# A two-layer graph network on one core: work by pairs of groups, weights through Ln and Exp, and a new order on every engine

## What was changed

- Two groups make a pair. TensorE does eight products for a pair into two banks of a ring of three pairs, and ScalarE evicts both banks in one instruction. The ring of h has eight pairs, and h is made three pairs ahead.
- GpSimd's operations are placed in windows: before each it waits until VectorE has made the h tiles of a given pair, after which VectorE takes statistics.
- The weights come from Ln and Exp on ScalarE (one table set, loaded once by hand) and one Newton step on GpSimd, the last product of which is taken together with the adjacency. VectorE's seed is gone.
- The normalised x1 is made by VectorE in one operation instead of two by GpSimd.
- The order on GpSimd is new: degree and support inputs of the next graph come ahead of the variance of the last half. TensorE's support product stands after pair 3 (group 7) instead of group 4.
- Inputs go through a ring of four slots. The blank graphs are gone; the first and last iterations are written out by themselves.
- The small PSUM tiles uvp and wsp are gone; their results share misc.

The core of the diff:

```diff
     UNITS = 4
     VUNITS = 2
     GROUPS = N // UNITS
+    PAIRS = GROUPS // 2
+    HALFP = PAIRS // 2
     COLG = 4
-    STEPS = GROUPS // COLG
     HALF = GROUPS // 2
-    LEAD = 6
+    HSTEPS = HALF // COLG
+    HALFN = HALF * UNITS
+    LEAD = 3
     HRING = 8
-    EARLY = 8
+    EARLY = 4
+    RING = 3
+    TURN = [p % RING for p in range(PAIRS - 1)] + [1]
+    SLOTS = 4
     BANK = 512
-    RING = 4
-    HSTEPS = STEPS // 2
-    BURST_B = 12
-    BURST_A = 28
...
+    PE_SUPPORT = 3
+    PE_LINEAR = 5
+    PE_HALF1 = 7
+    PE_TRANSPOSE = 9
+    PE_PROJECT = 10
+    PE_HALF0 = 14
...
-        ring = pb("ring", [128, RING, BANK])
+        ring = pb("ring", [128, 2 * RING, BANK])
-        uvp = pb("uvp", [128, 4, 128])
-        wsp = pb("wsp", [128, BANK])
...
+            def window(s, p):
+                wait_apart(gp, h_dve, (s - 1) * PAIRS + (LEAD + p + 1))
+            def degree(s, at):
                 gp.wait_ge(rsum_ready, s)
-                gp.tensor_tensor(deg[:, 0:1], rsum[:, ds(s, 1)], selfeps[:, :], ALU.add).then_inc(deg_ready, 1)
+                gp.tensor_tensor(deg[:, 0:1], rsum[:, ds(at, 1)], selfeps[:, :], ALU.add).then_inc(deg_ready, 1)
                 gp.wait_ge(deg_ready, s)
                 gp.tensor_tensor(deg[:, 1:2], deg[:, 0:1], neghalf[:, :], ALU.pow).then_inc(dis_ready, 1)
+            def scale_x(s, at):
+                gp.tensor_tensor(ahat_t[:, :].unsqueeze(1), adjt[:, ds(at, 1), :], ident[:, :].unsqueeze(1), ALU.add).then_inc(ahat_ready, 1)
                 gp.wait_ge(dis_ready, s)
-                gp.tensor_tensor(xs[:, :].unsqueeze(1), nodes[:, ds(s, 1), :], deg[:, 1:2].unsqueeze(1).broadcast_to([N, 1, F]), ALU.mult).then_inc(xs_ready, 1)
-                gp.tensor_tensor(ahat_t[:, :].unsqueeze(1), adjt[:, ds(s, 1), :], ident[:, :].unsqueeze(1), ALU.add).then_inc(ahat_ready, 1)
...
+            def raw_variance(s, half):
+                wait_apart(gp, a_stat, (s - 1) * PAIRS + (half + 1) * HALFP)
+                n0 = half * HALFN
+                gp.tensor_scalar(sq[:, :], st[:, n0:n0 + HALFN, 1], b2len[:, 2:3], sums[:, 3:4], ALU.mult, ALU.add).then_inc(sq_ready, 1)
+                wait_apart(gp, sq_ready, half_no(s, half))
+                gp.tensor_tensor(var_raw[:, :], sq[:, :], st[:, n0:n0 + HALFN, 2], ALU.add).then_inc(raw_ready, 1)
+            def variance(s, half):
+                wait_apart(gp, raw_ready, half_no(s, half))
                 gp.tensor_scalar(var[:, :], var_raw[:, :], 1.0 / HID, EPS, ALU.mult, ALU.max).then_inc(var_ready, 1)
...
+            def newton(s, half):
+                k = half_no(s, half)
+                gp.wait_ge(y0_ready, k)
+                gp.tensor_tensor(nw[:, 0, :], y0[:, :], var[:, :], ALU.mult).then_inc(nw_q, 1)
+                gp.wait_ge(nw_q, k)
+                gp.tensor_tensor(nw[:, 1, :], nw[:, 0, :], y0[:, :], ALU.mult).then_inc(nw_r, 1)
+                wait_apart(gp, nw_r, k)
+                gp.tensor_scalar(nw[:, 2, :], nw[:, 1, :], -0.5, 1.5, ALU.mult, ALU.add).then_inc(nw_c, 1)
+            def weights(s, half, at):
+                k = half_no(s, half)
+                C = HALF // COLG
+                n0 = half * C * UNITS
+                adj_v = adjt[:, ds(at, 1), :].rearrange("p o (q r) -> p (o q) r", q=COLG)[:, :, n0:n0 + C * UNITS]
+                gp.tensor_tensor(nw[:, 3, :].rearrange("p (c q e) -> p q c e", q=COLG, e=UNITS), adj_v.rearrange("p q (c e) -> p q c e", e=UNITS),
+                                 y0[:, :].rearrange("p (c q e) -> p q c e", q=COLG, e=UNITS), ALU.mult).then_inc(nw_w, 1)
+                gp.wait_ge(nw_w, k)
+                gp.wait_ge(nw_c, k)
+                z_v = z[:, ZW * half * HALF:ZW * (half + 1) * HALF].rearrange("p (g r) -> p g r", r=ZW)[:, :, ZP:ZW]
+                gp.tensor_tensor(z_v, nw[:, 3, :].rearrange("p (g e) -> p g e", e=UNITS),
+                                 nw[:, 2, :].rearrange("p (g e) -> p g e", e=UNITS), ALU.mult).then_inc(w_ready, 1)
+            def weights_by_node(s, half):
+                C = HALF // COLG
+                    after_earlier(gp, wsum_made, s - 1)
+                gp.tensor_tensor(wn[:, :, half * C:(half + 1) * C, :], nw[:, 3, :].rearrange("p (c q e) -> p q c e", q=COLG, e=UNITS),
+                                 nw[:, 2, :].rearrange("p (c q e) -> p q c e", q=COLG, e=UNITS), ALU.mult).then_inc(wn_ready, 1)
...
+            def iteration(s, first, last):
+                here = slot(gp, s)
+                if not last:
+                    ahead = slot(gp, s + 1)
+                    window(s, 0)
+                    degree(s + 1, ahead)
+                    window(s, 1)
+                    scale_x(s + 1, ahead)
+                if not first:
+                    back = slot(gp, s + (SLOTS - 1))
+                    window(s, 2)
+                    raw_variance(s - 1, 1)
+                    window(s, 3)
+                    variance(s - 1, 1)
+                    scale_beta(s - 1, back)
+                    window(s, 5)
+                    newton(s - 1, 1)
+                    window(s, 6)
+                    weights(s - 1, 1, back)
+                    weights_by_node(s - 1, 1)
+                if not last:
+                    window(s, 7)
+                    layer0_rstd(s + 1)
+                window(s, 9)
+                if not first:
+                    scale_b2(s - 1)
+                raw_variance(s, 0)
+                window(s, 10)
+                variance(s, 0)
+                window(s, 11)
+                if not last:
+                    keep_x1(s + 1, ahead)
+                window(s, 12)
+                newton(s, 0)
+                if not last:
+                    window(s, 13)
+                weights(s, 0, here)
+                weights_by_node(s, 0)
+                if not first:
+                    if not last:
+                        window(s, 14)
+                    combine(s - 1, back)
+                    if not last:
+                        window(s, 15)
+                    finish(s - 1, back)
...
+            def make_x1(s):
+                ve.wait_ge(l0_rstd, s)
+                ve.tensor_scalar(x1s[:, :], l0[:, 1, :], l0mv[:, 0:1], l0rs[:, 1:2], ALU.subtract, ALU.mult).then_inc(x1_ready, 1)
...
-            def move_a(g, base, s):
-                if g % COLG == 0:
-                    ac.wait_ge(contracted, (s - 1) * STEPS + (g // COLG + 1))
-                ac.wait_ge(a_made, base + (g + 1))
-                ac.activation(a[:, g, :].rearrange("p (b w e) -> p b e w", b=2, e=2),
-                              ring[:, g % RING, :].rearrange("p (b e w) -> p b e w", b=2, e=2), ACT.Copy).then_inc(a_moved, 1)
-            def move_uv(s, copy):
-                ac.wait_ge(uv_made, s)
-                ac.activation(uv[:, copy, 0, :], uvp[:, 0, :], ACT.Identity, bias=b1c[:, :]).then_inc(u_moved, 1)
-                ac.activation(uv[:, copy, 1, :], uvp[:, 1, :], ACT.Copy).then_inc(uv_late if copy else uv_moved, 1)
+            def move_a(s, p, base):
+                if p % HALFP == 0:
+                    after_earlier(ac, contracted, half_no(s - 1, p // HALFP))
+                ac.wait_ge(a_made, base + (p + 1))
+                r = 2 * TURN[p]
+                ac.activation(a[:, 2 * p:2 * p + 2, :].rearrange("p g x -> p (g x)").rearrange("p (c w e) -> p c e w", c=4, e=2),
+                              ring[:, r:r + 2, :].rearrange("p r x -> p (r x)").rearrange("p (c e w) -> p c e w", c=4, e=2),
+                              ACT.Copy).then_inc(a_moved, 1)
...
+            def log_variance(s, half):
+                k = half_no(s, half)
+                ac.wait_ge(var_ready, k)
+                ac.activation(lnv[:, :], var[:, :], ACT.Ln).then_inc(ln_ready, 1)
+            def inverse_root(s, half):
+                k = half_no(s, half)
+                ac.wait_ge(ln_ready, k)
+                ac.activation(y0[:, :], lnv[:, :], ACT.Exp, scale=-0.5).then_inc(y0_ready, 1)
+            def iteration(s, first, last):
+                base = (s - 1) * PAIRS if isinstance(s, int) else ac.snap((s - 1) * PAIRS)
+                for p in range(PAIRS):
+                    ahead = (p + LEAD) % PAIRS
+                    wraps = p + LEAD >= PAIRS
+                    if not (wraps and last):
+                        if ahead == 0:
+                            ac.wait_ge(u_early, s + 1)
+                            ac.wait_ge(uv_early, s + 1)
+                        if ahead == EARLY:
+                            ac.wait_ge(u_late, s)
+                            ac.wait_ge(uv_late, s)
+                        half_units(ahead)
+                    if p == 4 and not first:
+                        log_variance(s - 1, 1)
+                    if p == 4 and not last:
+                        move_supp(s + 1)
+                    if p == 4 and not first:
+                        inverse_root(s - 1, 1)
+                    if p == 8 and not first:
+                        move_wsum(s - 1)
```

(208 more changed lines are left out.)

383 lines of the change are left out of this document (127 added, 256 removed).

## What the kernel has to compute

```python
# layer 0
A_hat = A + eye(N)
d_inv_sqrt = (sum(A_hat, axis=-1) + EPS) ** (-0.5)
A_norm = d_inv_sqrt[:, :, None] * A_hat * d_inv_sqrt[:, None, :]
support = einsum('bnm,bmf->bnf', A_norm, X)
x = _layernorm(x + relu(einsum('bnf,of->bno', support, W) + b))
# layer 1
hi = einsum('bsh,hk->bsk', x, W1[:H])
hj = einsum('bsh,hk->bsk', x, W1[H:])
h = relu(hi[:, :, None, :] + hj[:, None, :, :] + b1)
y = einsum('bijk,kl->bijl', h, W2) + b2
y = _layernorm(y, gamma, beta)
out = einsum('bij,bijh->bih', adj, y)
x = _layernorm(x + out)
```

## Baseline

| what | value |
|---|---|
| median of three runs | 2605.63 us (2604.63 to 2605.85) |
| the profiled execution: its time, its span | 2605.99 us, 2604.1 us |
| granted TensorE clock | 0.995 of full speed |
| PE busy | 2459.6 us, 94% |
| DVE busy | 2450.1 us, 94% |
| ACT busy | 2340.7 us, 90% |
| POOL busy | 1174.2 us, 45% |
| first and last start of the row sums, one per graph | 5.5 and 2540.2 us |

### Profiler output for the unedited kernel

How to read it: one execution, slowest core, us unless ns; L and a number is a source line. 1 busy time by engine, 2 the same in 40 slices (tenths; PEclk the granted TensorE clock), 3 DMA queues, 4 the chain that set the end, 5 groups by cost and what they waited for, 6 DMA issues and landing times. The chain is left out here.

```text
span 2604.1 us, 78303 instructions
## 1 busy us (share of the span) xinstructions
PE 2459.6 (94%) x21259; PEld 2052.9 (79%) x21259; DVE 2450.1 (94%) x9261; ACT 2340.7 (90%) x6612; POOL 1174.2 (45%) x3319
## 2 busy tenths in 40 slices
PE   7999999999999999999999999999999999999996
PEld 5887888788878887887787778878887878788775
DVE  8999999999999999999999999999999999999996
ACT  6999899999989998999899989999999999899985
POOL 5444444444444444444444444444444444444444
PEclk9999999999999999999999999999999999999998
DMA  2220000000000000000000000000000000000000
GB/s 68 63 64 12 2 2 1 2 2 1 2 1 2 2 1 2 2 1 2 1 2 2 1 2 2 1 2 1 2 2 1 2 2 1 2 2 1 2 1 3
DMA packets 38456, 17.48 MB, mean 7 GB/s; under 512 B 4528, under 2 KB 38448, under 8 KB 38448
## 3 DMA queue, kind: packets, MB, share of 16 engines
q1 hardware_dynamic: 37584, 17.06, 2.3%
q10 hardware_dynamic: 864, 0.33, 0.0%
HBM read 13.18 MB, written 4.19 MB: 7 GB/s over the span
## 5 line engine op out<-in xcount | busy, mean ns | idle before, releaser
L629 PEld LDWEIGHTS ring<-w2m,h 128*128 128x128 f32 x16384 | 1871.5, 192 | 138.3 <-DVE h L391 81.4
L629 PE MATMUL ring<-w2m,h 128*128 128x128 f32 x16384 | 1933.5, 277 | 14.8 <-ACT a L553 13.0
L398 DVE BATCH_NORM_STATS2 st<-a 128x6 f32<-128x256 f32 x4098 | 1520.3, 411 | 122.2 <-ACT a L553 115.1
L553 ACT ACTIVATE a<-ring 128x512 f32<-128x512 f32 x2048 | 1349.8, 659 | 220.2 <-PE ring L629 218.9
L545 ACT ACTIVATE h<-uv 128x128 f32<-128x128 f32 x4108 | 1457.1, 422 | 0.0
L391 DVE TENSOR_SCALAR h<-uv 128x128 f32<-128x128 f32 x4108 | 1036.9, 292 | 4.8 <-ACT uv L560 4.8
L638 PE MATMUL contr<-a,z 128*32 128x512 f32 x4160 | 500.2, 620 | 15.0 <-POOL z L328 9.3
L638 PEld LDWEIGHTS contr<-a,z 128*32 128x32 f32 x4160 | 121.7, 108 | 283.7 <-issue 258.6
L347 POOL TENSOR_SCALAR eprs<-epmv 128x1 f32<-128x1 f32 x65 | 18.8, 289 | 424.0 <-DVE epmv L454 424.0
L273 POOL TENSOR_SCALAR l0rs<-l0mv 128x1 f32<-128x1 f32 x65 | 18.9, 291 | 297.5 <-DVE l0mv L418 297.5
L310 POOL TENSOR_TENSOR nw<-nw,var 128x64 f32<-128x64 f32 x387 | 136.9, 354 | 30.3
(11 more groups left out here) (78 smaller groups left out, 1031.4 us busy)
## 6 DMA issues: line engine op xcount, KB each, us to landing
nodes<-in_x SPq DMA_DIRECT2D x64, 64.0 KB, 1.7
adjn<-in_adj SPq DMA_DIRECT2D x64, 64.0 KB, 1.9
adjt<-in_adj_t SPq DMA_DIRECT2D x64, 64.0 KB, 1.9
out<-adjn SPq DMA_DIRECT2D x64, 64.0 KB, 1.6
ident<-in_ident ACTq DMA_DIRECT2D x1, 64.0 KB, 2.0
w0t<-in_w_t ACTq DMA_DIRECT2D x1, 64.0 KB, 2.3
b0r<-in_b ACTq DMA_DIRECT2D x1, 64.0 KB, 3.0
w1a<-in_w ACTq DMA_DIRECT2D x1, 64.0 KB, 3.0
```

The costliest lines, as they stand in the source:

```text
L398: last = ve.bn_stats(st[:, UNITS * g + 2 * pr:UNITS * g + 2 * pr + 2, :].rearrange("p e c -> p (e c)"), a[:, g, 2 * pr * HID:2 * pr * HID ...
L553: ac.activation(a[:, g, :].rearrange("p (b w e) -> p b e w", b=2, e=2), ring[:, g % RING, :].rearrange("p (b e w) -> p b e w", b=2, e=2), ...
L629: last = pe.matmul(ring[:, g % RING, HID * e:HID * (e + 1)], h[:, g % HRING, e, :], w2m[:, :], start=True, stop=True)
```

## Measured

The edit hardly moved the run time (+0.22%).

The changed kernel takes 2612.45 us (median of 13 runs, 2608.84 to 2612.91) against 2605.85 us (13 runs) for the kernel before: a ratio over all runs of 1.0022, 95% interval [1.0014, 1.0031]. The profiled execution spans 2607.0 us, before 2604.1, at a granted TensorE clock of 0.998 of full speed, before 0.995. It took 2608.84 us, the shortest of the 13 runs and 3.6 us under their median, so differences between traces are to be held against differences between spans.

The account below looks back on a forecast made before the run. The prediction took TensorE to bound the kernel, busy 2459.6 of 2604.1 us. It summed 2605.6 - 98.7 (wait for xs) - 8 (two ends) + 12 (new waits) to about 2510 us, range 2450 to 2590.

Parts of the forecast that it names:

- TensorE bounds the kernel: Whole kernel: TensorE busy 2459.6 of the span's 2604.1 us; busy term stays near that, less the blank contraction.
- The wait for xs goes, and is worth 98.7 us: TensorE's wait for GpSimd's xs before the next graph's support product: all 98.7 us taken off.
- The two ends give 8 us: Start and end of the kernel: dropping the leading graph 0 and its fills takes some 8 us more.
- New waits cost 12 us: Pair-grain waits, for TensorE's contraction weights through GpSimd and ScalarE, and ScalarE's in-order wait for the variance: 12 us added.
- GpSimd's windows lighten an engine that does not bound: VectorE's h operations, averaging 292 ns: fewer GpSimd operations, held to the statistics, lighten VectorE, making room rather than time.
- The two-bank eviction saves starts, Ln and Exp give part back: ScalarE: one start in two of 2048 saved, Ln and Exp give part back; room rather than time.
- The forecast's way to the slower side: Windows, Ln and Exp reach TensorE late, 1.4 us at each of 128 bursts: 179 us added, 2680 us; slower 0.12.

## Looking back

### Why the prediction was wrong

The main cause of the measured outcome: the kernel runs at TensorE's pace, its work is nearly unchanged, and the new order swapped one idle wait of TensorE for three others of about the same size. TensorE's idle time was 144.5 us before and is 151.8 us after. The wait for xs fell from 98.7 to 9.2 us; the waits for x1t and supp_t, which ScalarE copies, and for z, GpSimd's weights for the contraction, came to 63.1, 18.8 and 46.0 us, where they had been 0.5, 1.7 and 9.3; smaller waits fell by some 19 us. With GpSimd's windows (its waits for VectorE's progress) taken out and ScalarE's copy of x1t moved one pair earlier the changed kernel took 2488.6 us, 123.9 us less than as it was made, and with ScalarE's evictions bank by bank on top 2468.1 us.

Step by step:

- **TensorE bounds the kernel.** Right. In all eight kernels its busy time lies between 2435.5 and 2462.8 us, and the spans, from 2467.5 to 2607.0 us, differ mainly by its idle time. VectorE's 66 us and GpSimd's 405 us less work gave nothing.
- **The wait for xs goes, and is worth 98.7 us.** Right as to what goes. In the kernel before, with nothing changed but TensorE's support product and ScalarE's copy of its result two groups later, 75.7 us went; some 20 us of that wait moved on to the linear product, which then waited for that later copy (supp_t). The forecast took off the full length and kept nothing for the next wait in line.
- **The two ends give 8 us.** Right, with 10.5 us measured. A graph took 39.96 us before, by the starts of its row sums (63 graphs from 22.3 to 2540.0 us), so 2604.1 - 64 x 39.96 = 46.7 us lay outside. After, the rate is 40.17 us (61 graphs from 55.7 to 2505.9 us), and 36.2 us are outside. The graph itself became 0.21 us longer, 13 us in all, which ate it.
- **New waits cost 12 us.** This is the step that failed. The waits for x1t, z and supp_t are 127.9 us, against 11.5 before: 116.4 us more, nearly ten times the term. The forecast looked for them at the contraction, where z does cost 46.0 us, and gave no price to the two results that ScalarE copies for TensorE in its fixed order. There the pair grain acts: after a contraction ScalarE gets its first work after a pair of products instead of a group, and comes later to x1t. With TensorE handing over to ScalarE bank by bank, and nothing else changed, the kernel took 2565.6 us, and the waits for x1t and supp_t fell by 44.8 us. How much ScalarE's order alone decides shows in the other edit: its copy of x1t moved one pair earlier took that wait from 63.1 to 1.2 us.
- **GpSimd's windows lighten an engine that does not bound.** That was right. The forecast also named the windows in the path of the contraction's weights, but that whole path was in the 12 us. The windows hold z to VectorE's progress however early TensorE comes: with the windows out the kernel took 2568.4 us (44.1 less), and VectorE worked 11.5 us more. They also took back what was gained elsewhere: moving x1t alone gave 11.2 us with the windows (the wait for z rose from 46.0 to 110.1 us) and 79.8 us without. Of these two the windows weigh more: with x1t early, taking them out is worth 2601.22 - 2488.56 = 112.7 us. The bank-by-bank hand-over, worth 46.8 us with the windows in, shows that they didn't take back every gain.
- **The two-bank eviction saves starts, Ln and Exp give part back.** Both terms are small and cancel. In a stretch without waits ScalarE starts an eviction every 2.14 us per pair (1305.17, 1307.31, 1309.45) where it took 2 x 1.09 before; that is about 0.04 us per pair, some 40 us of 1024 pairs. It fits the run with the evictions split by bank again, in which ScalarE was busy 49.2 us longer, 0.048 us per pair. Ln and Exp are busy 64.5 us. ScalarE's busy time is 2339.2 us against 2340.7.
- **The forecast's way to the slower side** (weights late at every contraction, 1.4 us each) was right in kind and not in size: z is late at one of the two contractions of a graph, by 0.6 us. Its other half, that this could outweigh the wait for xs, came true only together with the waits for x1t and supp_t.

The shield of the windows fits a rule of the Trainium skill, "SBUF — State Buffer", section "SBUF: two separate sides": VectorE and GpSimd share a pair of ports under an exclusive lock, and when VectorE works in a two-port mode or with two SBUF inputs, the one of the two that comes second is blocked for the other's whole instruction. No run here shows in which mode the h operations run. The trace agrees in direction and bounds the worth: h operations average 281 ns with the windows and 287 without, the longest 477 and 553 ns. By that rule alone the windows look right; the runs show that they cost more than they save.

### What to carry to other kernels

Where one engine is busy nearly all the time, list its idle time by what ended it, before and after, and ask for each result that it awaits at which point of the producing engine's fixed order it is made; a reordering is worth about the change of that sum, and a removed wait can be found again at the next of them, as the 64 us were here that moved from x1t to z. Holding a helper engine to the pace of an engine that does not bound can put the bounding one on that pace too, and hide the gain of another edit. Coarser hand-overs saved little here, where starts already overlap, and delayed what stands behind them in the consumer's order.

### What the runs showed of the hardware

- One wait of TensorE cost more than its shown idle time: taking out the wait for x1t (0.97 us shown, once per graph) gave 1.24 us per graph where nothing else took it up. From the start of the products to the start of the second projection it was 3.25 us with the wait and 2.01 without. Of the 0.27 us beyond the idle time, 0.16 are an overlap of the projection with the products before it, and 0.11 a later start of the second projection; 63 graphs make 17 us of these, which is the 17.2 us by which TensorE's busy time fell.
- On ScalarE a 1024-wide eviction takes 1105 ns and a 512-wide one 659, so by means alone 213 ns would be saved per pair; start to start, with the four h tiles between, it is about 40 ns, since instructions overlap.
- With Ln and Exp beside Relu and Copy ScalarE loaded its table once in the whole kernel, in 1.28 us, as it did before without them; an Ln and an Exp of a 128 x 64 tile took 251 and 253 ns. The Trainium skill, "ScalarE: Activation LUTs", section "Table sets: the hidden batching unit", says that one set holds both functions, and the trace agrees. The same page of the Trainium skill, section "What ACT_TABLE_LOAD costs", puts a load at about 1283 ns and the drain that goes with a switch of sets at about 1380 ns. The trace has 1283 ns for the load; no run here shows the drain.
